# Key stage of a two-layer perceiver: all four projections of a quad in a row, then the sums of all four tiles in one run

## The edit

TensorE's order in a step changes. The sums of tiles 0 and 1 of the quad before no longer stand between the projections of tiles 1 and 2; all four sums follow the projection of tile 3. No instruction is added or taken away, and the other engines' programs are the same.

```diff
@@ -1676,9 +1676,6 @@
                     ins.then_inc(mark("mean_ps"), 1)
                     project(b, c, 0)
                     project(b, c, 1)
-                if prev:
-                    sums(b, c - 1, 0)
-                    sums(b, c - 1, 1)
                 if cur:
                     project(b, c, 2)
                 if nxt:
@@ -1686,8 +1683,8 @@
                 if cur:
                     project(b, c, 3)
                 if prev:
-                    sums(b, c - 1, 2)
-                    sums(b, c - 1, 3)
+                    for j in range(NQ):
+                        sums(b, c - 1, j)
```

## What the kernel has to compute

```python
def proj(t):                                   # t = ctx_1024, (4, 2048, 128)
    x = layer_norm(t, ln_g, ln_b) @ w_in.T     # w_in (8*128, 128)
    ...
f_q, f_k, f_v = (proj(q), proj(k), proj(v))    # k = v = ctx_1024
dots = jnp.einsum('hqnd,hqmd->hqnm', f_q, f_k)
kn = jnp.linalg.norm(f_k, axis=-1)
cosine_sim = dots / (qn[..., :, None] * kn[..., None, :])
k_var = jnp.var(f_k, axis=-1, ddof=1)
k_ratio = 2.0 * jnp.minimum(k_var, 1.0) / (k_var + 1.0)
var_component = jnp.einsum('hqn,hqm->hqnm', q_ratio, k_ratio)
...
out = jnp.einsum('hqnm,hqmd->hqnd', mixed, f_v)
```

## Where the time went without the edit

| | |
|---|---|
| time, median of 3 runs | 793.34 us (791.95 to 794.37) |
| profiled execution | 789.38 us |
| its span | 787.7 us |
| busy in the span: TensorE, VectorE, ScalarE, GpSimd | 87%, 67%, 51%, 18% |
| chain that ended last: TensorE | 76% of the span |
| stretch 100 to 140 us, in the key stage: TensorE, VectorE, ScalarE busy | 40.00, 30.59, 30.49 of 40 us |
| granted TensorE clock in that stretch | 1.00 |

### One profiled run, no edit

The page is one execution under the profiler, slowest core; times in us unless marked ns, Lnnn a source line. Parts: engine busy times, 40 slices in busy tenths (PEclk is TensorE's granted clock), DMA queues, the critical chain, the costliest instruction groups (busy, mean ns, idle before and its releaser), DMA issues.

```text
span 787.7 us, 20251 instructions
## 1 busy us (share of the span) xinstructions
PE 685.6 (87%) x7732; PEld 487.9 (62%) x7732; DVE 531.1 (67%) x1406; ACT 400.8 (51%) x1379; POOL 142.8 (18%) x208
## 2 busy tenths in 40 slices
PE   4899999999898967599947999999999963749997
PEld 3677777777667766389823555555555532228886
DVE  5577877878757574722277989888898625565554
ACT  2877778787553205344313666666666642024331
POOL 6122424234421000200010111111111001300000
PEclk9999999999999987599956999999999985969999
DMA  5100100202123024066440085265452031002200
GB/s 176 53 16 3 49 22 13 57 0 81 47 33 40 0 62 153 20 154 137 63 107 1 8 115 97 35 90 96 60 70 36 2 115 46 1 27 57 76 1 14
DMA packets 39389, 43.99 MB, mean 56 GB/s; under 512 B 7819, under 2 KB 33302, under 8 KB 37014
## 3 DMA queue, kind: packets, MB, share of 16 engines
q1 hardware_dynamic: 39318, 43.02, 25.9%
HBM read 25.71 MB, written 0.26 MB: 33 GB/s over the span
## 4 chain that ended last, share of the span: by engine, by line
PE 76%; DVE 12%; issue 5%; ACT 4%; DMA 2%; POOL 1%; SPq 1%; POOLq 0%; DVEq 0%
PE banks L1598 70%; PE banks L1601 5%; ACT sb_maskT L843 1%; DMA sb_ctxT_lo<-in_mask_Bx1xSxS_ik 1%; DVE sb_xn L1070 1%; DVE sb_arena L1228 1%; DVE sb_arena L466 1%; DVE sb_xn L1440 1%; DMA sb_rows<-in_L_xattn_ln_b 1%; DVE sb_qss L1213 1%; DVE sb_stats L1057 1%; POOL sb_rstd L669 1%; DVE sb_arena L1440 0%; DVE sb_arena L1131 0%; DVE sb_a_all L1189 0%
## 5 line engine op out<-in xcount | busy, mean ns | idle before, releaser
L1598 PE MATMUL banks<-sb_kp 128*128 128x512 f32 (+1 forms) x704 | 171.7, 386 | 4.4 <-DVE sb_kp L1124 2.9
L995 ACT ACTIVATE sb_w<-banks 128x1024 f32<-128x1024 f32 x128 | 131.2, 1025 | 83.8 <-PE banks L1598 83.3
L843 ACT ACTIVATE sb_maskT<-banks 128x128 f32<-128x128 f32 x512 | 133.0, 330 | 26.4 <-PE banks L1598 26.4
L1598 PEld LDWEIGHTS banks<-sb_kp 128*128 128x128 f32 x704 | 120.6, 195 | 30.4 <-issue 6.0
L843 ACT ACTIVATION_READ_ACCUMULATOR sb_maskT<-banks 128x1 f32 x512 | 124.6, 263 | 0.0
L1598 PE MATMUL banks<-sb_arena 128*32 128x256 f32 (+5 forms) x2160 | 104.6, 310 | 17.4 <-DVE sb_arena L466 6.6
L1598 PEld LDWEIGHTS banks<-sb_arena 128*32 128x32 f32 (+1 forms) x2160 | 73.1, 116 | 54.0 <-issue 32.3
L1440 DVE CUSTOM_DVE_ANT_0 sb_arena<-banks,sb_a_all 128x512 f32<-128x512 f32 x128 | 88.4, 691 | 24.4 <-PE banks L1598 24.0
L1440 DVE CUSTOM_DVE_ANT_0 sb_xn<-banks,sb_a_all 128x512 f32<-128x512 f32 x128 | 87.8, 686 | 0.0
L1598 PE MATMUL banks<-sb_w,sb_vaug 128*9 128x128 f32 x2048 | 80.3, 275 | 0.6 <-ACT sb_w L995 0.6
L1131 DVE TENSOR_TENSOR sb_arena<-sb_arena,sb_kw 128x1024 f32<-128x1024 f32 x64 | 75.5, 1222 | 1.9 <-DVE sb_kw L1147 0.7
(11 more groups left out here) (285 smaller groups left out, 1031.7 us busy)
## 6 DMA issues: line engine op xcount, KB each, us to landing
sb_kp<-sb_ctxT_hi SPq DMA_DIRECT2D x64, 128.0 KB, 4.3
sb_ctxT_hi<-in_ctx SPq DMA_DIRECT2D x16, 256.0 KB, 3.7
sb_arena<-in_ctx SPq DMA_DIRECT2D x16, 256.0 KB, 4.5
sb_w<-in_L_ffn_w SPq DMA_DIRECT2D x16, 256.0 KB, 3.7
sb_kp<-sb_ctxT_lo SPq DMA_DIRECT2D x32, 128.0 KB, 4.5
sb_w<-in_L_ffn_w SPq DMA_DIRECT2D x8, 512.0 KB, 3.5
sb_ctxT_lo<-in_mask_Bx1xSxS_ik SPq DMA_DIRECT2D x2, 1024.0 KB, 6.9
sb_ctxT_hi<-in_mask_Bx1xSxS_ik SPq DMA_DIRECT2D x2, 1024.0 KB, 7.9
```

Of the source, the lines that this page charges most:

```text
L843: ins = act.activation(sq[:, j % 2, h * D:(h + 1) * D], PS[:, 1 + 2 * (j % 2) + h // 4, h % 4 * D:(h % 4 + 1) * D], ACT.Square, accum_out= ...
L995: act.activation(pexp[:, t % 2, :], PS[:, 2 * (t % 2):2 * (t % 2) + 2, :] .rearrange("p a n -> p (a n)"), ACT.Exp, scale=float(D) ** -0.5) \
L1598: return pe.matmul(dst, lhsT, rhs, start=start, stop=stop, skip_group_check=True)
```

## A guess before measuring

TensorE was taken to bound the key stage, with ScalarE and VectorE having slack. The 793.3 us before plus 15 us lost in the key stage was given as 808.5 us, range 802 to 814.

## Measured

The edit cost 1.9% of the run time.

| | before | after |
|---|---|---|
| time, median | 792.64 us (789.32 to 794.37, 4 runs) | 808.52 us (805.45 to 809.35, 4 runs) |
| ratio | | 1.0194, 95% interval 1.0163 to 1.0225 |
| span of the profiled execution | 787.7 us | 807.6 us |
| TensorE busy | 685.6 us (87%) | 693.1 us (86%) |
| key stage ends (first transpose of `w` behind it) | 218.69 us | 232.22 us |

The kernel is 1.9% slower. The key stage ends 232.22 - 218.69 = 13.5 us after its end in the kernel before. Counted from the first projection, which started at 14.58 us before and at 14.04 us after, the stage took 204.11 and 218.18 us, 14.1 us more.

What follows compares the result with a forecast made beforehand.

Steps and rivals of the forecast that it cites:

- TensorE sets the pace and has no wait in a step that would hide the change: Key stage: TensorE has no long wait, a step takes 12.11 us, and ScalarE and VectorE have slack.
- Tile 2 may be projected about 5.09 us after the step's start, when the squares of tile 0 end: Key-stage step from 124.96: tile 0's squares end at 129.97, so tile 2's projection starts at about 130.05.
- From tile 2 to the sums the same work as before, 3.41 us, and at most 0.1 us more for VectorE's rows: Key-stage step, tile 2's projection to the sums: 134.54 - 131.13 = 3.41 us, plus at most 0.1 at the turn.
- VectorE's rows are ready at about the time tile 2 is done: Turn in the key-stage step: it needs VectorE's rows, ready at 131.71, about when tile 2 is done; at most 0.1 us added.
- The step becomes 13.4 us, 1.25 us longer: Key-stage step: 130.05 + 3.41 + 0.1 + 4.85 = 138.4, given as a step of about 13.4 us, 1.25 longer.
- the saving of one more switch: Key-stage step: one switch fewer from projections to sums, said to be already in the step's sum; about 0.35 us.
- Full loss in 13 steps, nothing or 1 us back at the ends: Key stage, 15 steps: full loss in 13, some 16 us; first and last cost nothing or give back about 1 us.
- The later stages don't change: Stages behind the key stage: no change in time claimed.
- The way to the other side, banks free sooner than read and only the saved switch left, 788 us: Key stage rival: no real wait for squares, about 0.35 us saved in each of 15 steps, 788 us; chance of faster 0.04.

## Looking back

### Why the prediction was right, and where its terms were off

The forecast was 808.5 us, slower, and the kernel took 808.52 us. The main cause: TensorE runs its matmuls in the order of the program, two pairs of PSUM banks take the projections, and in the changed order the third projection comes up before ScalarE has emptied the first pair. The fourth projection comes up before it has emptied the second pair, by a little. Before, sums that need neither the banks nor ScalarE filled that time. TensorE's waits for the squares in the key stage rose from 0.7 us to 17.6 us and the stage ended 13.5 us later. With one tile's sums put back between the projections, and all else as changed, the kernel took 792.79 us beside 792.45 us for the kernel before: the loss was gone. In the inner steps 0.11 us each were left, 12.22 us beside 12.11, and the ends of the stage gave these back.

That forecast and measurement agree to 0.02 us is luck. The forecast put 15 us into the key stage and nothing behind it; the stage ended 13.5 us later, and the terms below are off by 0.1 us a step to 2 us in all.

Point by point:

- *TensorE sets the pace and has no wait in a step that would hide the change.* Right: between 40 and 190 us the trace of before shows no wait of TensorE at all, and a step takes 12.11 us.
- *Tile 2 may be projected about 5.09 us after the step's start, when the squares of tile 0 end.* Right: 4.95 us in most steps of the changed kernel and 5.07 us in the step with a batch's first sums, with a wait of 1.0 to 1.15 us put down to ScalarE. The Trainium skill's "PSUM — Partial Sum Buffer", section "Engine vs sequencer instructions", states that matmuls start and complete in program order. The trace agrees: in a step that starts at 134.53 us, the scaled rows of tiles 0 and 1 were there at 136.44 + 2.43 = 138.87 us, and their sums still stood behind the projection that waited until 139.60. The Trainium skill's "Perfetto Trace Analysis", section "Optimization Strategy", says that the same gap repeated on the engine that should be saturated can mean too few SBUF or PSUM buffers. That fits what is seen here: 1.0 to 1.15 us in the first eleven inner steps, 0.9 us in the last two.
- *From tile 2 to the sums the same work as before, 3.41 us, and at most 0.1 us more for VectorE's rows.* Too little, as a wait was left out: it took 156.55 - 152.89 = 3.66 us. VectorE's rows did come in time in most steps (the turn started 154.38 - 152.89 = 1.49 us after tile 2, as before), but the projection of tile 3 then waited for the squares of tile 1, which follow tile 0's on ScalarE. It started 0.58 us after the turn, where it had been 0.36.
- *VectorE's rows are ready at about the time tile 2 is done.* Right, and worth more than a side remark. With the squares cut to a quarter, the changed order still took 13.13 us a step, because TensorE then waited 1.15 us for VectorE's rows in front of the turn. With the turn of the next rows moved behind the projection of tile 3 and full squares it took 13.73 us, as tile 3 now waited 0.40 us for the squares of tile 1. Only with both taken away did it fall to 11.76 us. Either limit alone holds at least most of the loss.
- *The step becomes 13.4 us, 1.25 us longer.* The sum was done wrongly: 138.4 - 124.96 = 13.4 us is 1.3 us longer than 12.11, not 1.25, and 13 such steps would have given 17 us. Measured were 13.30 us, 1.19 us longer. The start of tile 2 was 0.14 us earlier than forecast, the way from it to the sums 0.15 us longer, and the four sums in a row took 147.94 - 143.24 = 4.70 us where the sum had 4.85 us from two separate runs. So the saving of one more switch was not in that sum, though the prediction says that it was.
- *Full loss in 13 steps, nothing or 1 us back at the ends.* This term was mis-sized, in two ways that offset each other. The 13 inner steps lost 13 x 1.19 = 15.5 us. The part up to the second step with sums cost 41.24 - 40.17 = 1.1 us instead of nothing, and 1.6 us counted from the first projection, which came 0.54 us earlier in this profile (it scatters from 14.04 to 15.09 us over the seven kernels profiled): in the first step with sums the projection of tile 2 waited 1.95 us for squares and the turn 1.48 us for VectorE, where before the sums had waited 1.82 us. The last two steps gave back (218.69 - 197.64) - (232.22 - 214.17) = 3.0 us instead of up to 1. Half of that is waits: tile 3 no longer had sums ahead of it, so its squares and the last scaled rows came earlier, and in place of the 0.48 and 2.33 us that TensorE had waited for scaled rows it waited 0.91 and 0.40 us for squares. About 1.2 us is TensorE's clock, which the prediction did not look at: in the profile of before it fell to 0.50 after the wait of 2.33 us, and the last sums took 6.34 us, where at a clock of 1.00 they took 5.12 us (with one tile's sums put back) and 4.99 us (in the changed kernel). Whether every launch of the kernel before has this drop isn't known, as one was profiled. Together 15.5 + 1.1 - 3.0 = 13.5 us, against 15 forecast.
- *The later stages don't change.* By their programs they don't, and the medians differ by 15.9 us (12.9 to 17.8 by the interval of the ratio), which 13.5 us lies within. The two profiled executions differ by 19.9 us, so 6.4 us of that lie behind the stage. They are not the order's doing as far as the runs show: the part from the end of the key stage on took 569.0 us before and 575.4 us after, but 577.2 us with one tile's sums put back, a kernel whose median equals that of before. The scatter is in TensorE's busy time, 483.9, 491.0 and 492.0 us for the same 4976 matmuls, at a mean granted clock of 0.91, 0.90 and 0.89 there. What sets the clock in these stages stays open.
- *The way to the other side, banks free sooner than read and only the saved switch left, 788 us.* Not here. It is what remains when both waits are removed: the step of the changed order was then 11.76 us beside 12.11 us for the old order with the same short squares, 0.35 us less. Part of that may come from the late turn, which that run also had. The kernels' times, 782.60 and 785.27 us, lie too close for their intervals.

### What to carry to other kernels

Independent work between two uses of a scarce buffer is cover, and its value is the time until the buffer is free, not its own length: here 1.2 us of sums, not 2.3 us, were enough but for 0.11 us a step. Before moving such work, take from the trace when each consumer releases its buffer, and look at every other release near that moment too: if a second one ends within 0.1 us, as here, speeding up the first alone gives back next to nothing. Go on down the step to the last thing that a busy engine still has to release: here it was the second set of squares, and a step's length is that moment and the work behind it. Then do the ends of the pipelined stage apart, as they obey other waits than its inner steps.

### What the runs showed of the hardware beside this

The same later stages, with the same instructions, took from 569.0 to 577.2 us from one profiled execution to another, at mean granted clocks over the whole span of 0.921 to 0.932. In the inner steps of the key stage the granted clock stayed at 1.00, at 2.4 GHz, though TensorE now idled about 1 us in every 13.3: it was busy 36.79 of 40 us from 100 to 140 us, against 40.00 before. Single waits at the ends of the stage went both ways. In the kernel before, a wait of 2.33 us ahead of the last sums was followed by a clock of 0.50, 1.2 GHz, in the first part of those sums. With one tile's sums put back that wait was 1.10 us and the clock stayed at 1.00. Near the stage's start a wait of 1.41 us stood in front of the means in both kernels in which the turn was moved behind the projection of tile 3. With full squares the clock stayed at 1.00. With the squares cut to a quarter, where TensorE had no other wait behind it, the clock fell to 0.50 about 1.1 us after work had begun again, and the means and the four projections took 8.23 us beside 6.62 us at 1.00. So the length of a wait alone does not tell in these runs whether the clock falls; it has to be read from the trace.
